# Attention score products: from six bf16 pairs on 96 rows to three fp32r pairs on 48 rows of either array half, in a new order

## What was changed

q and k are split into two fp32r parts (high and rest), and three pairs of parts are stacked on 48 rows. Heads 0 and 1 of a group of four lie on rows 0 to 49, heads 2 and 3 on rows 64 to 113; the maxima add two rows of two fp32r parts. The order of the maxima's units alternates between the halves. In a step the products go maximum half 0, score 0, maximum half 1, score 1, where they were score 0, score 1, maximum half 0, maximum half 1; the maximum's unit and the step's two scores lie on opposite halves of the rows. ScalarE writes the high part straight from PSUM, next to the full copy, and GpSimd (VectorE for image 0) keeps one subtraction of the four operations of a split. The constant rows of ones come by four DMAs instead of GpSimd memsets. The bytes of the stacks stay as they were.

```diff
-PAIRS = 6
+PARTS, PAIRS = 2, 3
+LANES = 2
+LANE = P // LANES
+LANE_HEADS = GROUP // LANES
 SHIFT_ROW = PAIRS * DH
-STACK = SHIFT_ROW + 3
+STACK = SHIFT_ROW + PARTS
...
+def max_unit(n):
+
+    g, i = divmod(n, GROUP_ROWS)
+    lane = i % LANES
+    of_lane, t = divmod(i // LANES, TILES)
+    return g * GROUP + lane * LANE_HEADS + of_lane, t
...
+        def lane_rows(stk, h, rows):
+
+            at = lane_of(h) * LANE
+            return stk[at:at + rows, h // GROUP * LANE_HEADS + h % LANE_HEADS, :]
...
-                link(pool.memset(k_stack[n][SHIFT_ROW:STACK, :, :], 1.0))
...
-                if k:
-                    pool.wait_ge(rows_out, k * ROWS_INC)
-                link(pool.tensor_copy(parts[:, 0, :], full))
-                link(pool.tensor_tensor(full, full, parts[:, 0, :], ALU.subtract))
-                link(pool.tensor_copy(parts[:, 1, :], full))
-                pool.tensor_tensor(parts[:, 2, :], full, parts[:, 1, :], ALU.subtract).then_inc(qk_split, 1)
+                pool.tensor_tensor(parts[:, 1, :], full, parts[:, 0, :].bitcast(F32), ALU.subtract).then_inc(qk_split, 1)
...
-            def full_scores(k, n):
-                h, t = divmod(n, TILES)
-                if n % GROUP_ROWS == 0:
+            def full_scores(unit, c):
+                k, n = divmod(unit, STEPS)
+                h, t = max_unit(n)
+                if n % GROUP_ROWS == 0 and c == 0:
...
-                for c in range(HALVES):
-                    mm = pe.matmul(ps[:, M_BANK + 2 * (n % 2) + c, :], q_stack[k % 2][0:SHIFT_ROW, h, t * P:(t + 1) * P],
-                                   k_stack[k % 2][0:SHIFT_ROW, h, c * BANK:(c + 1) * BANK], start=True, stop=True)
-                mm.then_inc(full_ready, 1)
+                mm = pe.matmul(ps[:, M_BANK + 2 * (n % 2) + c, :],
+                               lane_rows(q_stack[k % 2], h, SHIFT_ROW)[:, t * P:(t + 1) * P],
+                               lane_rows(k_stack[k % 2], h, SHIFT_ROW)[:, c * BANK:(c + 1) * BANK], start=True, stop=True)
+                if c == HALVES - 1:
+                    mm.then_inc(full_ready, 1)
...
-                    if here and s + 1 < STEPS:
-                        scores(it, s + 1)
-                    if nxt and s + 1 == STEPS:
-                        scores(it + 1, 0)
-                    for unit in max_units(it, s):
-                        full_scores(unit // STEPS, unit % STEPS)
+                    units = list(max_units(it, s))
+                    for c in range(HALVES):
+                        if units:
+                            full_scores(units[0], c)
+                        if here and s + 1 < STEPS:
+                            scores(it, s + 1, c)
+                        if nxt and s + 1 == STEPS:
+                            scores(it + 1, 0, c)
+                    for unit in units[1:]:
+                        for c in range(HALVES):
+                            full_scores(unit, c)
...
-            def projected(kind, k, c, dst):
+            def projected(kind, k, c, dst, parts):
                 act.wait_ge(side_ready, side_at[kind, k, c] + 1)
                 if c == 0 and k:
                     act.wait_ge(qk_split, 2 * k)
+                    act.wait_ge(rows_out, k * ROWS_INC)
+                act.activation(parts[:, 0, c * BANK:(c + 1) * BANK], side, ACT.Copy).then_inc(q_high, 1)
+                q_highs[0] += 1
+                act.wait_ge(q_high, q_highs[0])
                 act.activation(dst[:, c * BANK:(c + 1) * BANK], side, ACT.Copy).then_inc(side_free, 1)
...
                 then(dve.tensor_scalar(max_parts[:, 0, :], turned_max, -1.0, None, ALU.mult))
-                then(dve.scalar_tensor_tensor(max_rest[:, :], turned_max, -1.0, max_parts[:, 0, :], ALU.mult, ALU.subtract))
-                dve.sem_inc(side_free, 1)
-                then(dve.tensor_copy(max_parts[:, 1, :], max_rest[:, :]))
-                dve.tensor_tensor(max_parts[:, 2, :], max_rest[:, :], max_parts[:, 1, :],
-                                  ALU.subtract).then_inc(max_split, 1)
+                then(dve.scalar_tensor_tensor(max_parts[:, 1, :], turned_max, -1.0, max_parts[:, 0, :].bitcast(F32),
+                                              ALU.mult, ALU.subtract))
+                dve.sem_inc(max_split, 1)
+                dve.sem_inc(side_free, 1)
```

More of the change, by code:

```diff
@@ L235, in build @@
         row_max = sb("row_max", [P, STEPS])
-        max_parts = sb("max_parts", [GROUP_ROWS, 3, P], BF16)
-        max_rest = sb("max_rest", [GROUP_ROWS, P])
+        ones_r = sb("ones_r", [PARTS, P], F32R)
+        max_parts = sb("max_parts", [GROUP_ROWS, PARTS, P], F32R)
         o_recip = sb("o_recip", [P, TILES // 2, GROUP])
@@ L251, in build @@
         ends_i = sb("ends_i", [P, EXPERTS], I32)
-        q_parts = sb("q_parts", [P, 3, TOK], BF16)
-        k_parts = sb("k_parts", [P, 3, TOK], BF16)
+        q_parts = sb("q_parts", [P, PARTS, TOK], F32R)
+        k_parts = sb("k_parts", [P, PARTS, TOK], F32R)
         big = sb("big", [P, 4 * HEADS * TOK // 2], F32R)
@@ L260, in stack, with lane_of @@
         def stack(n):
-            return big[0:STACK, n * BIG_Q:(n + 1) * BIG_Q].bitcast(BF16).rearrange("p (h t) -> p h t", h=HEADS)
+            return big[:, n * BIG_Q:(n + 1) * BIG_Q].rearrange("p (h t) -> p h t", h=HEADS // LANES)
+        def lane_of(h):
+            return h % GROUP // LANE_HEADS
+        def lane_rows(stk, h, rows):
+            at = lane_of(h) * LANE
+            return stk[at:at + rows, h // GROUP * LANE_HEADS + h % LANE_HEADS, :]
         q_stack = (stack(0), stack(2))
@@ L336, in dram @@
             return nc.dram_tensor(name, shape, dt, kind="Internal").ap()
-        q_rows = dram("q_rows", (PAIRS, P, TOK), BF16)
-        k_rows = dram("k_rows", (PAIRS, P, TOK), BF16)
+        q_rows = dram("q_rows", (PAIRS, P, TOK))
+        k_rows = dram("k_rows", (PAIRS, P, TOK))
         w_dram = dram("w_dram", (EXPERTS, P, W_COLS))
@@ L350, in build @@
         memset_done = sem("memset_done")
+        ones_done = sem("ones_done")
         root_done = sem("root_done")
@@ L372, in build @@
         qk_split = sem("qk_split")
+        q_high = sem("q_high")
         rows_out = sem("rows_out")
@@ L435, in build @@
         FROM_SP = 8
-        LATE_INC = 16 * len(late_consts)
+        ones_rows = [k_stack[n][lane * LANE + SHIFT_ROW:lane * LANE + STACK, :, :] for n in range(2) for lane in range(LANES)]
+        LATE_INC = 16 * (len(late_consts) + len(ones_rows))
         CONST_INC = 16 * len(consts)
-        ROWS_INC = PAIRS * 16
-        STACK_INC = 2 * 16
-        SHIFT_INC = 3 * 16
+        ROWS_INC = 2 * PARTS * 16
+        STACK_INC = 2 * LANES * 16
+        SHIFT_INC = PARTS * LANES * 16
         SENT_INC = TILES * 16
@@ L471, in rows_to_dram @@
                         sp.wait_ge(stack_in[(k - 1) % 2][g], ((k - 1) // 2 + 1) * STACK_INC)
[L472 to L476, removed]
+                sp.dma_start(q_rows[0:2].rearrange("s p t -> p s t"),
+                             q_parts[:, 0:1, :].bitcast(F32).broadcast_to([P, 2, TOK])).then_inc(rows_out, 16)
+                sp.dma_start(q_rows[2], q_parts[:, 1, :].bitcast(F32)).then_inc(rows_out, 16)
                 sp.wait_ge(qk_split, 2 * k + 2)
-                sp.dma_start(k_rows[0:3].rearrange("s p t -> p s t"), k_parts[:, 0:3, :]).then_inc(rows_out, 16)
-                sp.dma_start(k_rows[3:5].rearrange("s p t -> p s t"), k_parts[:, 0:2, :]).then_inc(rows_out, 16)
-                sp.dma_start(k_rows[5], k_parts[:, 0, :]).then_inc(rows_out, 16)
+                sp.dma_start(k_rows[0:2].rearrange("s p t -> p s t"), k_parts[:, :, :].bitcast(F32)).then_inc(rows_out, 16)
+                sp.dma_start(k_rows[2], k_parts[:, 0, :].bitcast(F32)).then_inc(rows_out, 16)
             def load_stacks(k, g):
@@ L485, in load_stacks @@
                     sp.wait_ge(score_ready, 2 * (k - 2) * STEPS + (g + 1) * STEPS)
[L486 to L490, removed]
+                for lane in range(LANES):
+                    first_head = g * GROUP + lane * LANE_HEADS
+                    for stk, rows in ((q_stack, q_rows), (k_stack, k_rows)):
+                        by_row = rows.rearrange("s (d h) t -> (s d) h t", h=HEADS)
+                        sp.dma_start(stk[k % 2][lane * LANE:lane * LANE + SHIFT_ROW,
+                                                g * LANE_HEADS:(g + 1) * LANE_HEADS, :].bitcast(F32),
+                                     by_row[:, first_head:first_head + LANE_HEADS, :]).then_inc(stack_in[k % 2][g], 16)
             def load_shift(k, g):
                 sp.wait_ge(max_split, 2 * k + g + 1)
[L494 to L497, removed]
+                for lane in range(LANES):
+                    for j in range(PARTS):
+                        row = lane * LANE + SHIFT_ROW + j
+                        sp.dma_start(q_stack[k % 2][row:row + 1, g * LANE_HEADS:(g + 1) * LANE_HEADS, :]
+                                     .rearrange("p h (t q) -> p (h t) q", q=P).bitcast(F32),
```

(50 more changed lines are left out.)

## The computation

```python
def _L1_attn_ref(x, W_qkv, W_out, b_out):
    HEADS, DIM_HEAD = 8, 16
    ...
    q, k, v, t = map(to_heads, (q, k, v, t))
    dots = jnp.einsum('bhid,bhjd->bhij', q, k) * scale
    attn1 = jax.nn.softmax(dots, axis=-1)
    out1 = jnp.einsum('bhij,bhjd->bhid', attn1, v)
    ...
    return out @ W_out + b_out

x = x + _L0_conv_ref(_gn(x), ...)
t = _to_tokens(x)
t = t + _L1_attn_ref(_ln_t(t), L1_attn_W_qkv, L1_attn_W_out, L1_attn_b_out)
t = t + _L1_ffn_ref(_ln_t(t), ...)
```

## Where the time went without the edit

| | |
|---|---|
| median of 3 runs | 2513.32 us (2512.49 to 2514.19) |
| profiled execution: own time | 2514.56 us |
| profiled execution: span | 2512.7 us, mean granted clock 0.946 |
| TensorE products busy, whole span | 2173.8 us (87%) |
| TensorE weight loads busy | 896.6 us (36%) |
| VectorE busy | 1882.6 us (75%) |
| ScalarE busy | 1451.4 us (58%) |
| GpSimd busy | 1115.1 us (44%) |
| chain that ended last, shares | PE 57%, POOL 14%, ACT 10%, DMA 7%, issue 6%, DVE 5% |

### One profiled run, no edit

One profiled execution on the slowest core, in us unless ns is written; L12 is line 12 of the kernel. 1 busy time (PEld: TensorE's weight loads), 2 busy tenths in 40 slices (PEclk: granted clock), 3 DMA queues, 4 the chain that ended last, 5 costly groups with the idle time before them and its releaser, 6 DMA issues.

```text
span 2512.7 us, 33117 instructions
## 1 busy us (share of the span) xinstructions
PE 2173.8 (87%) x11552; PEld 896.6 (36%) x11552; DVE 1882.6 (75%) x2555; ACT 1451.4 (58%) x2833; POOL 1115.1 (44%) x1240
## 2 busy tenths in 40 slices
PE   2589999999999999999999999999998437878843
PEld 1223332323333333323233333333232135666633
DVE  7877878888888888888888888888882256666632
ACT  1157766767766767767776767666666213444420
POOL 4303316253544526162535435263142446777764
PEclk9889999999999999999999999999998769999975
DMA  5412222231313132231313132322012058666659
GB/s 192 130 38 77 73 72 99 72 110 30 107 35 102 45 103 74 77 107 30 110 33 104 36 101 68 93 72 65 18 52 76 26 168 277 205 209 207 209 174 341
DMA packets 109926, 264.83 MB, mean 105 GB/s; under 512 B 23048, under 2 KB 40912, under 8 KB 103184
## 3 DMA queue, kind: packets, MB, share of 16 engines
q1 hardware_dynamic: 87600, 217.77, 27.9%
q0 software_dynamic: 17280, 35.95, 4.1%
q10 hardware_dynamic: 4880, 8.99, 1.0%
HBM read 154.63 MB, written 111.56 MB: 106 GB/s over the span
## 4 chain that ended last, share of the span: by engine, by line
PE 57%; POOL 14%; ACT 10%; DMA 7%; issue 6%; DVE 5%; SPq 1%; POOLq 0%; ACTq 0%; DVEq 0%
PE ps L857 17%; PE ps L845 15%; PE ps L825 12%; ACT region L1114 8%; POOL y_dram L732 6%; PE ps L802 2%; DVE row_max L1359 2%; DMA big<-w_dram 2%; DMA y_dram<-region 2%; DMA region<-y_dram 2%; POOL norm_v L625 1%; POOL region L629 1%; POOL region L628 1%; PE ps L889 1%; ACT region L1121 1%
## 5 line engine op out<-in xcount | busy, mean ns | idle before, releaser
L1359 DVE TENSOR_REDUCE row_max<-ps 128x1 f32<-128x1024 f32 x1024 | 1239.5, 1219 | 271.2 <-PE ps L825 239.9
L1114 ACT ACTIVATE region<-ps 128x512 f32<-128x512 f32 x2048 | 1111.6, 595 | 529.9 <-PE ps L845 510.6
L845 PE MATMUL ps<-big 99*128 99x512 bf16 x2048 | 666.1, 387 | 44.7 <-DMA big<-max_parts 12.1
L825 PE MATMUL ps<-big 96*128 96x512 bf16 x2048 | 618.1, 384 | 29.2 <-DMA big<-k_rows 18.4
L857 PE MATMUL ps<-region 128*32 128x512 f32 x4096 | 550.8, 610 | 0.7 <-ACT region L1114 0.7
L845 PEld LDWEIGHTS ps<-big 99*128 99x128 bf16 x2048 | 160.1, 98 | 695.2 <-ACT region L1114 648.9
L732 POOL DMA_INDIRECT y_dram<-region x284 | 272.0, 958 | 124.2 <-issue 82.6
L617 POOL TENSOR_TENSOR norm_v<-norm 128x8 f32<-128x8 f32 x32 | 6.7, 209 | 651.4 <-DVE norm L1350 651.4
L676 POOL DMA_INDIRECT xs_dram<-region,slot x256 | 254.5, 994 | 81.3 <-issue 71.9
L825 PEld LDWEIGHTS ps<-big 96*128 96x128 bf16 x2048 | 199.8, 99 | 245.6 <-DVE row_max L1359 30.3
L978 PE MATMUL ps<-big 128*128 128x512 f32 x284 | 128.3, 452 | 73.9 <-DMA big<-w_dram 73.2
(11 more groups left out here) (195 smaller groups left out, 2229.3 us busy)
## 6 DMA issues: line engine op xcount, KB each, us to landing
big<-w_dram SPq DMA_DIRECT2D x71, 514.0 KB, 4.7
big<-q_rows SPq DMA_DIRECT2D x32, 768.0 KB, 5.5
big<-k_rows SPq DMA_DIRECT2D x32, 768.0 KB, 7.9
region<-xs_dram SPq DMA_DIRECT2D x71, 264.0 KB, 2.9
region<-y_dram SPq DMA_DIRECT2D x16, 1024.0 KB, 10.6
region<-in_x SPq DMA_DIRECT2D x28, 512.0 KB, 9.3
q_rows<-q_parts SPq DMA_DIRECT2D x16, 768.0 KB, 3.9
k_rows<-k_parts SPq DMA_DIRECT2D x16, 768.0 KB, 3.5
```

Source lines behind the costliest of these rows:

```text
L825: mm = pe.matmul(ps[:, M_BANK + 2 * (n % 2) + c, :], q_stack[k % 2][0:SHIFT_ROW, h, t * P:(t + 1) * P], k_stack[k % 2][0:SHIFT_ROW, h, c * ...
L845: pe.matmul(ps[:, E_BANK + i, :], k_stack[k % 2][:, h, t * P:(t + 1) * P], q_stack[k % 2][:, h, c * BANK:(c + 1) * BANK], start=True, stop ...
L1114: act.activation(probs[:, u % 2, 2 * p + i, :], ps[:, E_BANK + i, :], ACT.Exp, scale=DH ** -0.5).then_inc(exp_done, 1)
L1359: dve.tensor_reduce(row_max[:, n:n + 1], ps[:, at:at + 2, :], AX.XY, ALU.max).then_inc(max_done, 1)
```

## Measured

Run time went up by 1.2%.

The kernel became slower: 2541.22 us (median of 9 runs) against 2512.89 us (10 runs of the kernel before beside it), a ratio of 1.0116 with a 95% interval of 1.0096 to 1.0136. The profiled execution took 2547.34 us, its span is 2545.5 us.

A forecast was written before the change was run, and what follows sets the result against it. TensorE was taken to set the attention pace, with VectorE next. Overlapping halves would cut a step from 1.79 to some 1.62 us, 1024 x 0.17 = 174 us, giving 2340 us, range 2245 to 2490 us.

The forecast's parts named there:

- That the halves overlap: Score and maximum products on opposite row halves work at once, taking some 0.4 us of a step off TensorE.
- A granted clock that falls: Clock falling as the array is used by halves and waits more; would eat part of the gain, no size given.
- The lead-in ... stay about as they are: Outside the steps: lead-in, DRAM trip (same bytes) and experts were to stay about as they are.
- The gain of 0.17 us a step: Attention steps: from 1.79 us to some 1.62 us, 174 us over 1024 steps.
- the next bound: VectorE in the attention steps: needs 1.52 us a step, at perhaps 93% busy, so a step of some 1.62 us.
- ScalarE's four copies: Four added copies of about 0.6 us an image, 0.04 us a step, on ScalarE, which needs 1.26 us a step.
- The strongest way to a slower kernel: Halves do not overlap and array shape switches cost 0.08 us more a step: 2595 us; slower overall had chance 0.16.
- the other sentence: The sentence on a falling granted clock, which would eat part of the gain; no size or chance of its own.

The follow-up runs named there:

- the runs with fillers at both ends: Kernel after plus two unread bf16 products a step in parts of the lead-in and last image: 2548.95 us on 128 rows, 2553.69 us on 50 rows.

## Afterwards

### Why the prediction was wrong

The prediction was 2340 us from 2513, by a gain of 0.17 us in each of 1024 steps (10.9 us an image), because TensorE set the pace and two row halves would work at once. The measured time was 2541 us, 28 us or 1.2% more than before.

The main cause is TensorE's granted clock. With products on half of the rows it falls to 1.2 GHz, or stays there, where before it was at 2.4 GHz. Lead-in, image 0 and last image together took 54.7 us more, most of it by the clock, and images 1 to 14 gave back 23.0 us. With the whole array given to the products that stand alone in the lead-in and the last image, the kernel took 2503.4 us. The second cause, of what is missing from the forecast, is that the gain of a step was taken too large.

- **That the halves overlap** was right. A maximum and a score start together, and four products hold TensorE for 0.67 us where they held it for 0.88 to 0.96. With every product over the whole array, and type, copies, order and number of products kept, images 1 to 14 took 1650.7 us in place of 1578.6. The Trainium skill ("TensorEngine Tiling (Array Packing)", "Key Properties") says that different tiles can load weights and multiply in parallel; the trace agrees, with both halves' products starting at 951.18 us.
- **The step that failed: "A granted clock that falls, as the array is used by halves and waits more, would eat part of the gain too."** It stood in the text without a price, and the sum took a gain in every step. While only scores on one half and the values were left in the last image, the granted clock fell to its lower level and stayed there, with TensorE busy for 93.8 of 96.8 us, and that image took 142.2 us in place of 113.4. With the same number of products, but over the whole array where no other product stands beside them, the last image took 110.4 us and the kernel 2503.4 us: 38 us less than the kernel after, and under the kernel before. That pays for all of the 28 us lost, and more.
- **"The lead-in ... stay about as they are"** failed, in the main for the same reason. The lead-in took 7.3 us more. Its first maximum's product started 2.6 us later, of which ScalarE's second copy is 1.9 us; the rest goes with the clock, which stayed low. Image 0 took 18.6 us more, with the values' products at 1.93 us in place of 1.07 while TensorE was at 1.2 GHz. With all products over the whole array the lead-in took 133.8 us for 138.8 and image 0 124.0 us for 138.5. Whole-array products in the lead-in alone did not help image 0: the clock fell at 125 us, some 9 us before that image began, and came back only at 207 us in its half-array steps, while with whole-array steps it was back at 138 us.
- **The gain of 0.17 us a step** was much too large, even without the clock. The forecast counted 1.24 us of busy time for a step's four products, but busy times with modelled ends overlap: by their starts the four took 0.88 to 0.96 us, so that the halves save 0.2 to 0.3 us and not 0.4. VectorE was to be the next bound, busy for 93%; in 300 to 1700 us it was busy for 1147.8 of 1400 us (82%), and its waits for the maxima's products grew from 170.0 to 203.0 us. Images that run the kernel after's code with no fall of the clock took 110.2 us (they occur in the runs with fillers at both ends), against 114.5 before: 4.3 us an image, or 0.07 us a step. In the kernel after images 2 to 13 took 113.2 us on average, so that the clock took another 3 us of each; images 1 to 14 gained 23.0 us in 896 steps, 0.026 us a step. An estimate from these numbers: with the clock and both ends kept as before, images 1 to 14 would have saved 14 x 4.3 = 60 us, and the kernel would have taken some 2450 us, inside the range but far from 2340.
- **Where in an image the clock falls.** By the starts of the exponentials, averaged over images 3 to 12, the quiet steps 34 to 47 take 21.73 us for 23.34, which is 0.115 us a step. Steps 12 to 23 take 26.00 us for 23.10, and there most of the gain of the others goes. In the images without a fall of the clock they take 23.9 us: of the 2.9 us lost, 2.1 are the clock's. It falls around step 13 of each of images 1 to 13, where TensorE stops for GpSimd's normalisation (1.89 us before the products at 869.51 us), and again around step 54 of eight of them. Before, and with whole-array products, it did not fall there. That it is the rows and not the gaps in TensorE's work is not shown for these images: with whole-array products TensorE was also busier, for 1643.5 of 1650.7 us against 1479.8 of 1578.6.
- **ScalarE's four copies, taken as 0.04 us a step on an engine with time to spare,** were put down by their busy time. But TensorE's next projection waits for the bank that they hold, 0.47 us at a time, 36 times in 300 to 1700 us. With the second copy left out, images 1 to 14 took 1549.1 us for 1578.6, and the kernel 2503.3 us for 2541.2.
- **The strongest way to a slower kernel** was said to be halves that do not overlap. They overlapped; the kernel became slower by the other sentence. Without the overlap, with every product over the whole array, it took 2575.4 us.
- **The order** was not part of the sum. With the score put back in front of the maximum the kernel took 2535.6 us, with an interval that overlaps that of the kernel after; the order is not the cause.

What stays open: why image 0 keeps the lower clock until 212 us (207 us behind a whole-array lead-in) while the later images, in the same mix of products, get full clock back after 3 to 14 us; and why, in the run without the second copy, the clock rose within the lead-in although its products used half of the rows. That the rows used decide over the clock in the last image is shown (over the whole array TensorE was busy there for 102.85 of 110.40 us at 0.92, on half of the rows for 136.10 of 142.20 us at 0.66); what about them does it, the half or the number of rows, is not.

### What to carry to other kernels

Before products are moved to part of the array, look for the stretches where they have no partner (lead-in, last tile, drain): there nothing overlaps, and here these stretches paid 28.8 us at the end alone through the granted clock. Give products that stand alone the whole array, and keep the halves for the steady stretch. The run that shows this adds up the two heads of both halves in those products, so a kernel for use would first have to keep the second head out, which no run tried. How long products hold the engine is read from their starts, not from busy times whose ends overlap. A copy added on an engine with time to spare is priced by who waits for the buffer that it holds, not by its busy time.

### What was not expected of the hardware

- The granted clock was at its lower level from 1901 us to the end of the last image while TensorE was busy for 93.8 of 96.8 us; over the whole image the mean clock is 0.66. The same products by count over 114 rows in place of 50 ran at 0.92. Before, with 99 rows, it was 0.89.
- In the steady images, too, the clock falls: with halves it was at the lower level for 102.4 us of images 1 to 14, before and with whole-array products for none. An image with no fall took 110.2 us, the average of images 2 to 13 was 113.2 us.
- From the first of four products to the values right behind them, the median of 300 to 1700 us is 0.67 us with halves (283 steps) and 1.12 us over the whole array (271 steps): the halves win a factor of about 1.7. The Trainium skill ("TensorEngine Tiling (Array Packing)", "Theoretical Speedup") gives up to 2 for a contraction of 64 or less; this trace stays under it. The pairs start 0.34 us apart, but that isn't the pace of the halves: behind the values the first whole-array product, too, starts the next one 0.34 us later, and only those after it come at 0.23 us. A third product on the same half comes 0.24 us after the second:

```profile
1888.34 0.49 PE L846 MATMUL ps<-big 48*128 48x512 f32 x1
...
1888.67 0.39 PE L846 MATMUL ps<-big 48*128 48x512 f32 x1
...
1888.91 0.39 PE L846 MATMUL ps<-big 48*128 48x512 f32 x1
```

- A stretch whose granted clock reads 1.00 can be one without a record: in the kernel after, the first 212 us read 1.00 while, in image 0, the values took 1.93 us in place of 1.07.
